# Routing a batch by halves, moving shared units, and writing block-form queries from PSUM

### Which function is being tuned?

```python
def _L0_attn_ref(hidden_states, ...):      # H = 16 heads of d = 8, chunks of w = 32
    q = (hidden_states @ Wq.T + bq) * (1.0 / np.sqrt(d))
    k = hidden_states @ Wk.T + bk
    v = hidden_states @ Wv.T + bv
    ...
    scores = jnp.einsum('bcxhd,bcyhde->bcxhey', cq, ck3).reshape(b, s, h, 3 * w)
    ...                                    # previous, own and next chunk; ends masked
    probs = jax.nn.softmax(scores, axis=-1)
    attn = jnp.einsum('bcwhpd,bcdhep->bcwhe', cp, cv3)
    return attn.reshape(b, s, e)

def _L0_ffn_ref(x, shared_w1, shared_w2, experts_w1, experts_w2, gate_w):
    # HIDDEN = 512, 8 experts, top 2
    shared = silu(x_flat @ shared_w1.T) @ shared_w2.T
    top_k_gates, top_k_idx = jax.lax.top_k(x_flat @ gate_w.T, 2)
    top_k_gates = softmax(top_k_gates, axis=1)
    ...                                    # selected: the two experts' silu layers, weighted
    return (shared + selected).reshape(B, S, D)

x = x + 0.5 * _L0_ffn_ref(_layernorm(x), ...)
x = x + _L0_attn_ref(_layernorm(x), ...)
x = x + 0.5 * _L0_ffn_ref(_layernorm(x), ...)
```

### Which lines change?

In the first round all 16 shared units stand ahead of the routed ones; in the second 3 do, and 13 follow. SyncE issues the eight clears in three groups ahead of the loads of tiles 6, 7 and 8, once their places are known, and no longer behind the list of the other 30 tiles. Batch 1 of the second round is chosen, ranked and scattered in two halves of four tiles: the first half's logits are made in attention block 15, the second half's after the shared units. GpSimd's spreading is gone: ScalarE writes the queries from PSUM into block form in four passes of 128x512, with mask and bias per partition. Half 1 of batch 0 is normalised, turned and projected inside blocks 0 to 2. In the second round the last combines stand between the last shared units.

```diff
-FRONT, LEAD = 14, 8
+FRONT, LEAD = B * TILES, 3
...
-            def clear_tails(r):
-
-                for e in range(NEXP):
-                    at = sp.value_load(clear_at[0:1, e:e + 1], min_val=0, max_val=(NEXP * REGION - 1) * P)
-                    sp.dma_start(rows[bass.ds(at, P), :], zero[:, :]).then_inc(cleared, 16)
+            def clear_tail(e):
+
+                at = sp.value_load(clear_at[0:1, e:e + 1], min_val=0, max_val=(NEXP * REGION - 1) * P)
+                sp.dma_start(rows[bass.ds(at, P), :], zero[:, :]).then_inc(cleared, 16)
...
+            CLEAR_AHEAD_OF = {6: range(0, 3), 7: range(3, 6), 8: range(6, NEXP)}
...
                 for j in range(ROUTED):
+                    if j in CLEAR_AHEAD_OF:
+                        sp.wait_ge(tails_ready, r + 1)
+                        for e in CLEAR_AHEAD_OF[j]:
+                            clear_tail(e)
                     if j == FULL:
                         sp.wait_ge(tiles_ready, 2 * r + 2)
-                        clear_tails(r)
                         sp.wait_ge(scattered[1], 16 * 2 * TILES * (r + 1))
...
-            for no in range(HALF):
-                spread_q(no)
-            gather(0, 1, 0, HALF)
-            for no in range(HALF, TILES):
-                spread_q(no)
-            gather(0, 1, HALF, TILES)
+            gather(0, 1, 0, TILES)
             for h in range(2):
                 norm_half(A_B1, 1, h)
-            for no in range(TILES, TILES + HALF):
-                spread_q(no)
             norm_half(R1B0, 0, 0)
-            for no in range(TILES + HALF, 2 * TILES):
-                spread_q(no)
             norm_half(R1B0, 0, 1)
-            scatter(1, 0, 0, HALF)
+            scatter(2, 0, 0, 2)
             norm_half(R1B1, 1, 0)
-            scatter(1, 0, HALF, TILES)
+            scatter(2, 0, 2, TILES)
             rstd_half(R1B1, 1, 1)
-            scatter(1, 1, 0, TILES)
+            scatter(3, 1, 0, HALF)
+            scatter(4, 1, HALF, TILES)
...
             def queries(b, h, banks):
 
+                if b == 0 and h == 0:
+                    s.wait_ge(qbias_ready, 1)
                 s.wait_ge(q_proj, 2 * b + h + 1)
                 if b:
-                    s.wait_ge(qbd_ready, HALF * (h + 1))
-                s.activation(qt[:, h * 512:(h + 1) * 512], ps[:, banks[h], :], ACT.Identity,
-                             bias=bias[:, 0:1]).then_inc(q_taken, 1)
+                    s.wait_ge(s_ready, HALF * (h + 1))
+                spread = qbd[:, h * HALF:(h + 1) * HALF, :].rearrange("p t (q k) -> p t q k", k=HG)
+                for k in range(HG):
+                    last = s.activation(spread[:, :, :, k], ps[:, banks[h], :].rearrange("p (t q) -> p t q", q=P),
+                                        ACT.Identity, bias=qbias[:, k:k + 1], scale=const("qmask")[:, k:k + 1])
+                last.then_inc(q_taken, 1)
...
@@ TensorE @@
             def first_side(blk):
 
+                if blk == 1:
+                    pe.wait_ge(half_copied, 2 * A_B0 + 2)
+                    value_proj(A_B0, 0, 1, SIDE_ATTN)
+                if blk == 2:
+                    pe.wait_ge(k_ready, 2)
+                    query_proj(0, 1, SIDE_ATTN)
...
+                if blk == 15:
+                    pe.wait_ge(pos_taken, 3)
+                    turn_half(R1B1, 1, 0, SIDE_ATTN)
...
             def second_side(blk):
 
+                if blk == 1:
+                    key_proj(0, 1, SIDE_ATTN)
...
                 if blk == 15:
-                    pe.wait_ge(pos_taken, 3)
-                    turn_half(R1B1, 1, 0, SIDE_ATTN)
+                    pe.wait_ge(half_copied, 2 * R1B1 + 1)
+                    logits(R1B1, 1, SIDE_ATTN, 0, HALF)
...
-            units(0, FRONT + FULL - 1, 50)
+            units(0, FRONT + FULL - 1, 52)
             turn_half(A_B0, 0, 0, SIDE_RUN)
-            units(0, 50, 51)
+            units(0, 52, 53)
             value_proj(A_B0, 0, 0, SIDE_RUN)
-            units(0, 51, 52)
+            units(0, 53, 54)
             key_proj(0, 0, SIDE_RUN)
-            units(0, 52, 53)
+            units(0, 54, UNITS)
             query_proj(0, 0, SIDE_RUN)
-            units(0, 53, 54)
-            turn_half(A_B0, 0, 1, SIDE_RUN)
-            units(0, 54, UNITS)
-            value_proj(A_B0, 0, 1, SIDE_RUN)
             pe.wait_ge(act_ready, UNITS)
             pe.wait_ge(xt_ready, ROUTED)
             scores(0)
             units(0, UNITS, UNITS + 1)
-            key_proj(0, 1, SIDE_RUN)
             pe.wait_ge(y_copied, UNITS)
             turn_prob(0, 0)
-            query_proj(0, 1, SIDE_RUN)
+            pe.wait_ge(q_taken, 1)
+            turn_half(A_B0, 0, 1, SIDE_ATTN)
             turn_prob(0, 1)
...
-            units(1, 1, 3)
+            units(1, 1, 2)
+            pe.wait_ge(logits_taken, 4)
+            ranks(3, SIDE_ATTN, HALF)
+            pe.wait_ge(tiles_ready, 3)
+            units(1, LEAD - 1, LEAD)
 
             pe.wait_ge(x2_ready, BLOCKS)
             turn_half(R1B1, 1, 1, SIDE_RUN)
-            units(1, 3, 4)
-            logits(R1B1, 1, SIDE_RUN)
-            units(1, 4, 6)
-            ranks(3, SIDE_RUN)
-            units(1, 6, LEAD - 1)
-            pe.wait_ge(tiles_ready, 3)
-            units(1, LEAD - 1, LEAD + FULL - 1)
+            units(1, LEAD, LEAD + 1)
+            pe.wait_ge(pos_taken, 4)
+            logits(R1B1, 1, SIDE_RUN, HALF, TILES)
+            units(1, LEAD + 1, LEAD + 3)
+            ranks(4, SIDE_RUN, HALF)
+            units(1, LEAD + 3, LEAD + FULL - 1)
             pe.wait_ge(tiles_ready, 4)
             units(1, LEAD + FULL - 1, UNITS + 1)
...
@@ VectorE, the second round @@
+            def third_rows(q):
+                v.wait_ge(pos_taken, q + 1)
+                step(v.tensor_tensor(third_row[:, :], second_row[:, :], taken[:, 1, :], ALU.add))
...
+            G3, G4 = (0, HALF), (HALF, TILES)
+            first_choice(3, *G3)
...
+            take_ranks(3, SIDE_ATTN, 1, *G3)
             norm_apply(R1B1, 1, 1)
+            token_rows(1, *G3)
...
+            take_logits(4, SIDE_RUN, *G4)
+            first_choice(4, *G4)
...
+            take_ranks(4, SIDE_RUN, 2, *G4)
+            token_rows(1, *G4)
...
+            LAST_COMBINED_AT = {49: 0, 50: 1, 51: 2, 52: 3, 53: 4, 54: 5}
+
+            def last_combine(t):
+
+                v.wait_ge(y_copied, unit_no(1, ROUTED + TILES + t) + 1)
+                add_expert(1, 1, t, 0)
+                add_expert(1, 1, t, 1)
...
             drain(1)
-            v.wait_ge(y_copied, 2 * UNITS)
-            for t in range(TILES):
-                add_expert(1, 1, t, 0)
-                add_expert(1, 1, t, 1)
+            for t in range(6, TILES):
+                last_combine(t)
```

More of the change, by code:

```diff
@@ L259, in window_part @@
                 for k in range(CPB):
+                    if b == 0 and h == 0 and part == 2 and k == CPB - 1:
+                        sp.wait_ge(v_ready, 2)
                     step, own = divmod(k + part - 1, CPB)
@@ L275, in windows @@
             def windows(b, h):
-                sp.wait_ge(v_ready, 2 * (b + 1))
+                sp.wait_ge(v_ready, 1 if b == 0 and h == 0 else 2 * (b + 1))
                 if b and h:
@@ L378, in norm_half, with scatter @@
                                    ALU.mult).then_inc(xn_ready, 1)
-            def scatter(f, b, lo, hi):
-                pool.wait_ge(route_ready, f * B + b + 1)
+            def scatter(q, b, lo, hi):
+                pool.wait_ge(route_ready, q + 1)
                 for t in range(lo, hi):
@@ L420, in _ @@
             scatter(0, 0, 0, TILES)
-            scatter(0, 1, 0, TILES)
+            scatter(1, 1, 0, TILES)
             gather(0, 0, 0, 6)
@@ L569, in _ @@
             units(0, 0, 2)
-            exp_gap(0)
+            exp_gap(0, 1)
             units(0, 2, 5)
@@ L574, in _ @@
             units(0, 5, 11)
-            exp_gap(1)
-            units(0, 11, 13)
+            exp_gap(1, 2)
+            units(0, 11, FRONT - 1)
             s.wait_ge(tiles_ready, 1)
             s.wait_ge(w_in, 16 * 2)
-            units(0, 13, 16)
-            routed_units(0, 16, 22)
+            units(0, FRONT - 1, 18)
+            routed_units(0, 18, 24)
             s.wait_ge(tiles_ready, 2)
-            routed_units(0, 22, 48)
-            units(0, 48, 50)
+            routed_units(0, 24, 52)
             copy_half(A_B0, 0, 0, SIDE_RUN)
-            units(0, 50, 52)
+            units(0, 52, 54)
             keys(0, 0, SIDE_RUN)
-            units(0, 52, 53)
+            units(0, 54, UNITS)
             queries(0, 0, SIDE_RUN)
-            units(0, 53, 54)
-            copy_half(A_B0, 0, 1, SIDE_RUN)
-            units(0, 54, UNITS)
             for blk in range(BLOCKS):
@@ L594, in _ @@
                 if blk == 13:
-                    exp_gap(2)
-            units(1, 0, 3)
+                    exp_gap(2, 3)
+            units(1, 0, LEAD - 1)
+            s.wait_ge(tiles_ready, 3)
+            units(1, LEAD - 1, LEAD)
```

(229 more changed lines are left out.)

78 lines of the change are left out of this document (35 added, 43 removed).

### What does the profiler show before the change?

The page is one execution under the profiler, slowest core; times in us unless marked ns, Lnnn a source line. Parts: engine busy times, 40 slices in busy tenths (PEclk is TensorE's granted clock), DMA queues, the critical chain, the costliest instruction groups (busy, mean ns, idle before and its releaser), DMA issues.

```text
span 407.8 us, 14195 instructions
## 1 busy us (share of the span) xinstructions
PE 356.6 (87%) x4926; PEld 331.0 (81%) x4926; DVE 264.1 (65%) x820; ACT 206.5 (51%) x502; POOL 168.3 (41%) x182
## 2 busy tenths in 40 slices
PE   7899876799999977979999999899986999999950
PEld 7889876799998855868867887789975999999950
DVE  4987874265578844794746378746885466668652
ACT  1232445166665446766677567822444366665310
POOL 3667772000077378433064204851373000373274
PEclk9699999699999998875999689979999699999995
DMA  8911222322243135100130111111123223243323
GB/s 253 411 56 53 77 80 73 90 59 67 79 111 93 51 104 138 50 3 2 24 71 3 32 46 46 35 48 29 32 87 104 66 60 90 74 126 84 91 53 90
DMA packets 41789, 32.04 MB, mean 79 GB/s; under 512 B 5376, under 2 KB 39040, under 8 KB 41472
## 3 DMA queue, kind: packets, MB, share of 16 engines
q1 hardware_dynamic: 37344, 22.36, 18.4%
q0 software_dynamic: 4096, 8.40, 7.6%
q10 hardware_dynamic: 288, 0.44, 0.3%
HBM read 15.77 MB, written 11.86 MB: 68 GB/s over the span
## 4 chain that ended last, share of the span: by engine, by line
PE 58%; DVE 12%; POOL 8%; issue 8%; DMA 5%; ACT 4%; SPq 4%; POOLq 0%; DVEq 0%
PE ps L707 17%; PE ps L691 17%; PE ps L760 7%; PE ps L779 6%; PE ps L737 4%; POOL expert_rows L384 4%; POOL got L398 3%; ACT prob L522 3%; PE ps L674 2%; PE ps L625 2%; SPq L309 2%; PE ps L617 2%; SPq L310 1%; DMA xrow<-expert_rows 1%; DVE nmx L1339 1%
## 5 line engine op out<-in xcount | busy, mean ns | idle before, releaser
L707 PE MATMUL ps<-w,act 128*128 (+1 forms) x880 | 122.5, 284 | 3.8 <-issue 1.9
L496 ACT ACTIVATE th<-ps 128x512 f32<-128x512 f32 x110 | 65.7, 597 | 106.2 <-PE ps L691 105.9
L707 PEld LDWEIGHTS ps<-w,act 128*128 128x128 f32 x880 | 110.9, 198 | 6.5 <-issue 3.2
L398 POOL DMA_INDIRECT got<-expert_out,out_slot_i x64 | 61.0, 953 | 119.0 <-DMA expert_out<-yall 99.3
L1289 DVE SCALAR_TENSOR_TENSOR act<-th,ps 128x512 f32<-128x512 f32 x110 | 75.5, 686 | 31.9 <-ACT th L496 30.5
L691 PE MATMUL ps<-xt,w1u 128*128 128x128 f32 x624 | 85.1, 280 | 7.0 <-issue 6.9
L384 POOL DMA_INDIRECT expert_rows<-xn,slot_i x64 | 63.1, 986 | 56.6 <-DVE slot_i L1054 38.5
L691 PEld LDWEIGHTS ps<-xt,w1u 128*128 128x128 f32 x624 | 78.3, 197 | 8.4 <-issue 8.4
L522 ACT ACTIVATE prob<-ps,nmx 128x96 f32<-128x96 f32 x256 | 62.0, 379 | 25.1 <-DVE nmx L1339 24.9
L488 ACT ACTIVATE w1u<-w 128x512 f32 x78 | 49.1, 630 | 20.6 <-issue 16.6
L760 PE MATMUL ps<-cst,prob 128*96 128x128 f32 x256 | 46.0, 321 | 6.4 <-ACT prob L522 3.3
(11 more groups left out here) (105 smaller groups left out, 311.5 us busy)
## 6 DMA issues: line engine op xcount, KB each, us to landing
xrow<-expert_rows SPq DMA_DIRECT2D x78, 64.0 KB
expert_out<-yall SPq DMA_DIRECT2D x16, 256.0 KB, 2.4
vwin<-vsb SPq DMA_DIRECT2D x44, 72.0 KB
w<-w1t SPq DMA_DIRECT2D x1, 2048.0 KB, 11.3
w<-w2t SPq DMA_DIRECT2D x1, 2048.0 KB, 13.9
expert_rows<-xn,slot_i POOLq DMA_INDIRECT x64, 2.2
expert_rows<-zero SPq DMA_DIRECT2D x16, 64.0 KB
got<-expert_out,out_slot_i POOLq DMA_INDIRECT x64, 2.6
```

The costliest lines, as they stand in the source:

```text
L398: pool.indirect_dma_start(out=got[:, k, t, :], out_offset=None, in_=yrows[0:(ROUTED if b else FIRST) * P, :], in_offset=bass.IndirectOffse ...
L496: s.activation(th[:, k, :], ps[:, H_BANK + k, :], ACT.Tanh, scale=0.5).then_inc(th_ready, 1)
L707: last = pe.matmul(ps[:, Y_BANK + i % 2, 0:D], act[:, i % 2, c * P:(c + 1) * P], w, start=(c == 0), stop=(c == KCH - 1))
```

### What were the times without the change?

| what | value |
|---|---|
| median of 3 runs | 411.22 us (408.82 to 414.18) |
| the profiled execution, time / span | 409.6 us / 407.8 us |
| PE busy | 356.6 us, 87% |
| DVE busy | 264.1 us, 65% |
| ACT busy | 206.5 us, 51% |
| POOL busy | 168.3 us, 41% |
| ACT, one activation 128x512 (L496) | 597 ns, x110 |
| POOL, one scatter (L384) / gather (L398) | 986 ns / 953 ns, x64 each |
| PE busy in 58 to 75 us | 11.52 of 17 us |
| PE busy in 134 to 153 us | 15.82 of 19 us |
| PE busy in 153 to 275 us (attention) | 111.63 of 122 us |
| PE busy in 300 to 316 us | 10.09 of 16 us |
| PE busy in 380 to 408 us | 13.22 of 28 us |

### Did it help?

The kernel now needs 3.7% more time.

The changed kernel took 427.94 us (median of 4 runs, 420.58 to 430.40) beside 410.15 us for the kernel before (4 runs, 408.82 to 414.18). The ratio, which leaves out the two longest executions of the changed kernel, is 1.0371 (95% interval 1.027 to 1.0473): it is slower by 3.7%.

What follows compares the result with a forecast made beforehand. The prediction took TensorE's waits in both routing rounds and before attention as what the change acts on. Its terms, 4 + 4 + 1 - 2 + 7 = 14 us of 411, gave 397 us, 8 in 10 between 388 and 408.

Steps and rivals of the forecast that it cites:

- the nine extra passes inside the blocks cost 2 us: Attention blocks: nine additional ScalarE passes, each about 0.6 us, were to cost 2 us in all.
- 1 us from ending GpSimd's products: Blocks 2 to 4: eight spreads gone from GpSimd let the gathers of batch 1 run on, worth 1 us.
- 4 us from the first round: First routing round: earlier clears and two more shared units ahead fill TensorE's 4.82 us row-load wait, 4 us off.
- 4 us from the start of attention: Last tanh to first scores, 9.9 us: some 8 us of batch 0's second half moves into blocks 0 to 2, 4 us net.
- 7 us from the second round: Second routing round: scattering the first half early starts GpSimd some 7 us sooner, five shared units move behind; 7 us off.
- strongest way to slower: Held values, passes and a starved lead together, then moved waits returning with a slower clock: 420 us; slower given 0.06.
- the passes ahead of the exponentials: Attention blocks, part of the 420 us slower case: the passes stand ahead of the exponentials; slower given 0.06.
- the moved values: Block 1, part of the 420 us slower case: values of the second half hold the first mix; slower given 0.06.
- the short lead: Routing, part of the 420 us slower case: DVE's doubled routing steps starve the three-unit lead; slower given 0.06.

### Why was the prediction wrong?

The prediction was 397 us, faster by 14; the kernel took 427.94, slower by 3.7%.

**The main cause is the four ScalarE passes that write the queries into block form.** Put alone into the kernel before they took it from 407.18 us (403.32 to 412.76) to 426.03 us (421.88 to 426.85); taken out of the changed kernel (420.58 to 430.40), with one pass and GpSimd's products in their place, they left 412.35 us (411.14 to 413.02). That is 19 and 16 us by the medians, 19 and 9 by the shortest executions: most of the loss. Of the 17.0 us between the spans of the changed kernel and of the one with one pass, 12.6 lie in the two blocks that project batch 1's queries.

They are not the whole miss. With one pass the kernel was still 5 us slower than the kernel before, where the forecast's other terms, 4 for the first round, 4 for the start of attention and 7 for the second round, make it 15 us faster.

**The step that failed: "the nine extra passes inside the blocks cost 2 us".** Two sizes were wrong in it. The pass was taken at the 0.6 us of other activations of 128x512, but a pass that writes every fourth column took 1.23 us, and four in a row 4.29 us, where the kernel before had one of 0.69. And they were priced as ScalarE's time, though ScalarE stands in TensorE's path there: in program order the passes lie between the third and the fourth group of exponentials, and the key projection waits for them because it writes the bank that they read. TensorE stood 3.94 and 3.52 us in the two blocks that project batch 1's queries, and its granted clock there fell from 1.00 to 0.76, so that a key projection of 1.12 us took 2.08. Those two blocks grew from 16.0 to 28.8 us, 12.8 us at two of the three places that the forecast's 2 us was to cover; the same two blocks took 28.5 us with the passes alone and 16.3 with one pass. With adjacent columns, where a pass took 0.78 us, they took 21.9.

**Not seen: 1 us from ending GpSimd's products.** With the passes alone and the products gone, the last tiles' tanh stood behind the passes (143.6 us against 140.4), GpSimd waited 9.31 us for the results to be stored, and its last gather of batch 1 began at 167.8 us against 167.7 before.

**Right in its mechanism, sized too small: 4 us from the first round.** The wait of 4.82 us for the tiles behind the clears went. The first of those tiles started 4.2 us earlier although two more shared units, 1.89 us each, stood ahead of it: by that sum TensorE was some 8 us ahead there.

**Wrong in its mechanism: 4 us from the start of attention.** The forecast took 9.9 us from a tanh (134.99 us) to the first scores as a wait of TensorE. They were steps of a chain through several engines, and three more tanh followed that one (at 137.74, 140.39 and 143.14 us); on TensorE the only wait among them is 0.31 us, the rest is products of units and projections (kernel before, TensorE):

```profile
140.19 1.06 PE L707 MATMUL ps<-w,act 128*128 x8
141.55 0.66 PE L617 MATMUL ps<-cst,xn 128*128 128x128 f32 x4 [0.31 <-DVE xn L939]
142.05 1.06 PE L691 MATMUL ps<-xnt,w 128*128 128x128 f32 x8
142.94 1.06 PE L707 MATMUL ps<-w,act 128*128 128x128 f32 x8
143.84 1.06 PE L646 MATMUL ps<-wv,xnt 128*128 128x128 f32 x8
144.82 0.48 PE L737 MATMUL ps<-kt,qbd 32*128 32x96 f32 x8
```

Of the second half of batch 0 only the turn (L617) and the value product (L646) stood there, about 1.5 us of TensorE. The first scores came 4.8 us earlier in all, the first round's gain included, after 4.62 us of standing still for the passes; with one pass and GpSimd's products 6.5 us, after 2.10 us for the first product. And the moved work came back inside the blocks: in that run attention took 141.5 us against 132.8, so its last normalisation began 2.2 us later than before. Of those 8.7 us, 3.2 lie in blocks 0 to 6, where two of VectorE's adds beside GpSimd's products took 4 us longer than two others, 3.2 in blocks 9 to 14, and 2.1 in block 15 and behind it (20.5 us against 18.4), where the first half's logits now are and the granted clock was 0.60 against 0.81. What caused each part was not tested.

**Right in its mechanism, lost by a neighbour: 7 us from the second round.** The first half's scatters began 3.1 us after the last normalisation before the round instead of 12.8, and the last scatter was issued 10 us earlier, counted from there. But the round did not get shorter (131.3 us against 130.2). The clears need the counts of both halves, which VectorE had only 13.7 us after that point, and with three shared units ahead in place of eight, the loads of tiles 6 to 8 already stood behind them in SyncE's queue. TensorE waited 4.34 us for tile 6, ran on at the lower clock, and VectorE, which makes the list of the other tiles between its units, finished it late too, 33 us after that point instead of 25. With the clears behind those loads (and one pass) the kernel took 404.72 us instead of 412.35, and the round 124.7 us: 5.5 less than before, of the 7 that were forecast. The other tiles began 9.0 us earlier there than in the kernel before, which is about the price of the five shared units that no longer stand ahead of them (9.4 us at 1.89 each); they run at the end, while the last results are gathered.

The forecast named the passes ahead of the exponentials, the moved values and the short lead as its strongest way to slower, at 420 us, and gave slower 6 in 100. The passes were at work, and so was the short lead, though the clears in SyncE's queue starved it and not VectorE's routing steps; for the moved values TensorE stood 0.71 us before the first mix. What the forecast lacked was a reading of what waits for ScalarE in the blocks that project queries.

### What carries over to other kernels?

Before moving work to an engine with free time, read whose output the busy engine waits for at that very point: an engine 51% busy over the span can be on the path in the stretch where the work lands, and here the bottleneck paid the wait and a lower clock behind it. Before pricing a stretch of the chain as a wait of the bottleneck, read that engine's own timeline there: of 9.9 us it stood still for 0.31. Take the price of an instruction from a row of the same form, output step included. And when a lead is cut short, look at what else stands in the queues between that lead and the loads that it covered.

### What did the runs show of the hardware?

A ScalarE pass of 128x512 float32 from PSUM took 1230 ns with every fourth float written and 777 ns with adjacent ones, scale and bias per partition in both. The Trainium skill, "SBUF — State Buffer", section "Door 1: The DMA port swizzle", says that SBUF has lines of 16 bytes and that each access which crosses to a new line pays a penalty; a step of four floats is such a step, and the two durations agree with it. No other step was run, so that the lines are the reason is not shown.

Two VectorE adds of gathered rows took 4.64 us while GpSimd ran four products of 128x512 from 164.75 us on for 4.03 us, and 0.59 us right after. GpSimd's four products were not slower for it: in the kernel before, with no such add beside them, they took 4.02 us. The Trainium skill, "SBUF — State Buffer", section "Who interferes with whom", says that a VectorE instruction with two SBUF inputs contends with a GpSimd instruction that reads SBUF; this trace agrees, with the delay on VectorE's side alone.
